# Interleaved stack rows with six copies a batch, a reordered set-up, and projections one batch ahead

## The edit

- The stacks' rows are interleaved: element row k of a group lies at partition 4k + r, with r the kind of part (0 to 2), so that one transfer of 256 KB carries a whole part. A batch has 6 transfers in place of 24. The score matmuls read 31 rows in place of 24, and 32 in place of 25 with the shift; rows r = 3 are filled with 0 in `q_stack` and -1 in `k_stack`, by transfers that ScalarE issues from two small tiles which GpSimd fills; the memset of the whole `k_stack` goes.
- Set-up: the weights' parts, the values' parts and the lambdas are waited for apart; the weights are split first, the lambdas within the first step, and the fills of `v_aug` write only the columns that nothing else writes.
- Projections, transposes and copies move one step later: one batch ahead of the scores. Only batch 0 is projected, and batch 1 transposed, ahead of the first step. The waits that guard shared banks move with them.

```diff
@@ -239,11 +239,12 @@
 
 
 
-    ROWS = 3 * HS
+
+    ROWS = 4 * HS - 1
     SLOTS = 12
-    SETUP = 25
+    LAMBDAS = 9
     TINY = 1e-18
-    STACK_IN = 16 * 3 * UNITS
+    STACK_IN = 16 * 3
...
@@ -305,13 +306,19 @@
     y_bank, m_bank, n_bank = banks[3][:, 0, :], banks[3][:, 1, :], banks[1][:, 1, :]
 
     weights_in = sem("weights_in")
+    vw_in = sem("vw_in")
+    cw_in = sem("cw_in")
     lam_loaded = sem("lam_loaded")
     setup_pool = sem("setup_pool")
     setup_dve = sem("setup_dve")
     lam_exp = sem("lam_exp")
     lam_set = sem("lam_set")
     consts_ready = sem("consts_ready")
-    stack_set = sem("stack_set")
+    fills_ready = sem("fills_ready")
+    stack_set = [sem(f"stack_set{i}") for i in range(4)]
+    v_set = sem("v_set")
+    w_ready = sem("w_ready")
+    vw_ready = sem("vw_ready")
...
+    zero_rows, minus_rows = probs[0][:, 0, 0, :], probs[1][:, 0, 0, :]
...
@@ -388,35 +396,30 @@
         def _(sp):
             for i, name in enumerate(("q1_w", "q2_w", "k1_w", "k2_w")):
                 sp.dma_start(w_raw[:, i, :], t[name]).then_inc(weights_in, 16)
-            sp.dma_start(x_in[0][:], x_t[0]).then_inc(x_in_loaded[0], 16)
-            sp.dma_start(vw[:].rearrange("p h d -> p (h d)"), t["v_w"]).then_inc(weights_in, 16)
-            sp.dma_start(cw[:], t["c_w"].rearrange("(k p) n -> p k n", p=P)).then_inc(weights_in, 16)
+                if i == 1:
+                    sp.dma_start(x_in[0][:], x_t[0]).then_inc(x_in_loaded[0], 16)
+            sp.dma_start(vw[:].rearrange("p h d -> p (h d)"), t["v_w"]).then_inc(vw_in, 16)
+            sp.dma_start(x_in[1][:], x_t[1]).then_inc(x_in_loaded[1], 16)
+            sp.dma_start(cw[:], t["c_w"].rearrange("(k p) n -> p k n", p=P)).then_inc(cw_in, 16)
             for i, lam in enumerate(t["lambdas"]):
                 row = lam.rearrange("(o h) d -> o (h d)", o=1)
                 sp.dma_start(lam_in[:, i, :], row.broadcast_to([P, H * HS])).then_inc(lam_loaded, 16)
-            sp.dma_start(x_in[1][:], x_t[1]).then_inc(x_in_loaded[1], 16)
+
             def spread_high(n, j):
 
                 sp.wait_ge(part_hi_done, 2 * n + j + 1)
                 wait(sp, exp_ready, 2 * SLOTS * (n - 3))
-                if j == 1 and n < 4:
-                    sp.wait_ge(stack_set, n + 1)
                 stack = (q_stack, k_stack)[j][n % 4]
                 for r in ((0, 2), (0, 1))[j]:
-                    for u in range(UNITS):
-                        at = 32 * u + HS * r
-                        sp.dma_start(stack[at:at + HS].bitcast(F32), part_hi[j][32 * u:32 * u + 32].bitcast(F32)
-                                     ).then_inc(stack_in[j][n % 4], 16)
+                    sp.dma_start(stack[r:P:4].bitcast(F32), part_hi[j][:].bitcast(F32)
+                                 ).then_inc(stack_in[j][n % 4], 16)
 
             def spread_low(n, j):
 
                 sp.wait_ge(part_done, 2 * n + j + 1)
                 wait(sp, exp_ready, 2 * SLOTS * (n - 3))
                 stack, r = (q_stack, k_stack)[j][n % 4], (1, 2)[j]
-                for u in range(UNITS):
-                    at = 32 * u + HS * r
-                    sp.dma_start(stack[at:at + HS].bitcast(F32), part_lo[j][32 * u:32 * u + 32].bitcast(F32)
-                                 ).then_inc(stack_in[j][n % 4], 16)
+                sp.dma_start(stack[r:P:4].bitcast(F32), part_lo[j][:].bitcast(F32)).then_inc(stack_in[j][n % 4], 16)
 
             def load_weights(e):
 
@@ -431,12 +434,11 @@
                 sp.dma_start(t["w_parts"][e][:, :, 0:HID], fw_hi[:].bitcast(F32)).then_inc(fw_stored, 16)
                 sp.dma_start(t["w_parts"][e][:, :, HID:2 * HID], fw_lo[:]).then_inc(fw_stored, 16)
 
-            for n in range(2):
-                for j in range(2):
-                    spread_high(n, j)
-                    spread_low(n, j)
-                sp.wait_ge(xT_ready, n + 1)
-                sp.dma_start(x_in[n][:], x_t[n + 2]).then_inc(x_in_loaded[n], 16)
+            sp.wait_ge(xT_ready, 1)
+            sp.dma_start(x_in[0][:], x_t[2]).then_inc(x_in_loaded[0], 16)
+            for j in range(2):
+                spread_high(0, j)
+                spread_low(0, j)
             for i in range(B + 4):
                 for s in range(SLOTS):
                     if s == 0 and i == 0:
@@ -461,13 +463,13 @@
                         sp.dma_start(t["x1"][:, NQT * n:NQT * n + NQT, :], row_of(n)[:, 0]).then_inc(x1_stored, 16)
                     if s == 4 and split_at(i) is not None:
                         store_weights(split_at(i))
-                    if s == 4 and live(i + 4):
-                        sp.wait_ge(xT_ready, i + 3)
-                        sp.dma_start(x_in[i % 2][:], x_t[i + 4]).then_inc(x_in_loaded[i % 2], 16)
-                    if s == 5 and live(i + 2):
+                    if s == 4 and live(i + 3):
+                        sp.wait_ge(xT_ready, i + 2)
+                        sp.dma_start(x_in[(i + 1) % 2][:], x_t[i + 3]).then_inc(x_in_loaded[(i + 1) % 2], 16)
+                    if s == 5 and live(i + 1):
                         for j in range(2):
-                            spread_high(i + 2, j)
-                            spread_low(i + 2, j)
+                            spread_high(i + 1, j)
+                            spread_low(i + 1, j)
             sp.wait_ge(x1_stored, 16 * B)
             sp.wait_ge(fw_stored, 32 * NE)
 
@@ -476,6 +478,8 @@
             nc.gpsimd.memset(ident[:], 0.0).then_inc(setup_pool, 1)
             nc.gpsimd.memset(causal[:], 0.0).then_inc(setup_pool, 1)
             nc.gpsimd.memset(neg_half[:], -0.5).then_inc(setup_pool, 1)
+            nc.gpsimd.memset(zero_rows, 0.0).then_inc(fills_ready, 1)
+            nc.gpsimd.memset(minus_rows, -1.0).then_inc(fills_ready, 1)
             pool.wait_ge(setup_pool, 3)
             nc.gpsimd.affine_select(out=ident[:], in_=ident[:], compare_op=ALU.not_equal, fill=1.0,
                                     base=0, pattern=[[-1, P]], channel_multiplier=1).then_inc(setup_pool, 1)
@@ -483,8 +487,6 @@
                                     base=0, pattern=[[-1, P]], channel_multiplier=1).then_inc(setup_pool, 1)
             pool.wait_ge(setup_pool, 5)
             nc.gpsimd.tensor_copy(ident_bf[:], ident[:]).then_inc(consts_ready, 1)
-            for i in range(4):
-                nc.gpsimd.memset(k_stack[i][:].bitcast(F32), -1.0).then_inc(stack_set, 1)
             route.set_up_pool(pool)
 
             def split_weights(e, k):
@@ -579,8 +581,11 @@
 
         @block.scalar
         def _(act):
-            act.wait_ge(setup_dve, SETUP)
-            nc.scalar.activation(lam_sum[:], lam_sum[:], ACT.Exp).then_inc(lam_exp, 1)
+            act.wait_ge(fills_ready, 2)
+
+            def fill_stack(i):
+                act.dma_start(q_stack[i][3:P:4].bitcast(F32), zero_rows).then_inc(stack_set[i], 16)
+                act.dma_start(k_stack[i][3:P:4].bitcast(F32), minus_rows).then_inc(stack_set[i], 16)
 
             def high_x(n):
                 act.wait_ge(xT_ready, n + 1)
@@ -662,15 +667,24 @@
                 nc.scalar.activation(xrt[:], y_bank[:, 0:NQT * P], ACT.Copy).then_inc(rx_saved, 1)
 
             for n in range(2):
-                high_x(n)
-                high_part(n, 0)
-                save_v(n)
-                high_part(n, 1)
-            high_x(2)
+                fill_stack(n)
+            high_x(0)
+            high_part(0, 0)
+            save_v(0)
+            high_part(0, 1)
+            high_x(1)
+            for i in range(2, 4):
+                fill_stack(i)
             for i in range(B + 4):
                 for s in range(SLOTS):
+                    if s == 0 and i == 1:
+                        for k in range(4):
+                            act.wait_ge(stack_set[k], 32)
                     if live(i - 1):
                         exponential(i - 1, s)
+                    if s == 3 and i == 0:
+                        act.wait_ge(setup_dve, LAMBDAS)
+                        nc.scalar.activation(lam_sum[:], lam_sum[:], ACT.Exp).then_inc(lam_exp, 1)
                     if s == 0 and live(i - 2):
                         save_y(i - 2, 2)
                     if s == 1 and live(i - 1):
@@ -679,22 +693,22 @@
                         save_y(i - 2, 3)
                     if s == 2 and live(i - 1):
                         send_shift(i - 1, 1)
-                    if s == 3 and live(i + 2):
-                        save_v(i + 2)
-                    if s == 4 and live(i + 2):
-                        high_part(i + 2, 0)
+                    if s == 3 and live(i + 1):
+                        save_v(i + 1)
+                    if s == 4 and live(i + 1):
+                        high_part(i + 1, 0)
                     if s == 4 and live(i - 2):
                         square_den(i - 2)
-                    if s == 5 and live(i + 2):
-                        high_part(i + 2, 1)
+                    if s == 5 and live(i + 1):
+                        high_part(i + 1, 1)
```

(165 more changed lines are left out.)

## What the kernel has to compute

```python
q1, q2, k1, k2 = heads(q1_w, 8), heads(q2_w, 8), heads(k1_w, 8), heads(k2_w, 8)
v = heads(v_w, 16)
att1 = softmax(where(causal, q1 @ k1.T * scale, -inf))
att2 = softmax(where(causal, q2 @ k2.T * scale, -inf))
lam = exp(sum(lambda_q1 * lambda_k1, -1)) - exp(sum(lambda_q2 * lambda_k2, -1)) + LAMBDA_INIT
y = (att1 - lam * att2) @ v
y = (y - mean(y)) / sqrt(var(y) + EPS) * (1 - LAMBDA_INIT)
x = layernorm(x + y @ c_w)
logits = x @ gate_w + gate_b
top_w, top_i = top_k(logits, 2)
combine = softmax(top_w) spread over top_i
out = sum_e combine[e] * (gelu(x @ w1[e] + b1[e]) @ w2[e] + b2[e])
out = out + gelu(x @ ws1 + bs1) @ ws2 + bs2
x = layernorm(x + out)
```

## Where the time went without the edit

| what | value |
|---|---|
| time, median of 3 runs (lowest, highest) | 1497.32 us (1493.37, 1499.99) |
| time of the profiled execution | 1494.36 us |
| its span | 1492.6 us |
| PE, DVE, ACT, POOL busy over the span | 1262.9, 1071.2, 953.1, 908.7 us |
| PE busy in 0:40, 40:80, 80:120, 120:160 us | 10.27, 18.65, 32.68, 35.18 us |
| granted TensorE clock in the same stretches | 0.90, 0.50, 0.62, 0.87 |
| PE busy in 160:400, 400:700, 700:980 us | 220.70 of 240, 273.07 of 300, 252.62 of 280 us |
| granted clock in these three | 0.91 in each |
| busy share of the DMA engines in these three | 0.53, 0.54, 0.45 |

### One profiled run, no edit

How to read it: one execution, slowest core, us unless ns; L and a number is a source line. 1 busy time by engine, 2 the same in 40 slices (tenths; PEclk the granted TensorE clock), 3 DMA queues, 4 the chain that set the end, 5 groups by cost and what they waited for, 6 DMA issues and landing times. The chain is left out here.

```text
span 1492.6 us, 31773 instructions
## 1 busy us (share of the span) xinstructions
PE 1262.9 (85%) x10601; PEld 841.2 (56%) x10601; DVE 1071.2 (72%) x2409; ACT 953.1 (64%) x1484; POOL 908.7 (61%) x1448
## 2 busy tenths in 40 slices
PE   2478989989989989998899998983399999999974
PEld 2244555655555555555555555542277777777643
DVE  4256877787797797697698698641566666667897
ACT  1035776666676676576677666551288887878776
POOL 2014656558867867767777867766404555565576
PEclk9558989989999898899899899785699999999998
DMA  3546563645545663544645544001355666664453
GB/s 56 68 63 79 93 96 92 81 100 88 107 100 93 114 88 101 95 90 106 97 104 100 105 79 80 22 18 43 113 192 201 214 240 222 225 234 152 128 155 106
DMA packets 114154, 169.44 MB, mean 114 GB/s; under 512 B 16101, under 2 KB 64151, under 8 KB 108874
## 3 DMA queue, kind: packets, MB, share of 16 engines
q1 hardware_dynamic: 103626, 149.43, 44.7%
q0 software_dynamic: 9088, 16.94, 4.1%
q10 hardware_dynamic: 1280, 1.05, 0.4%
HBM read 78.83 MB, written 38.97 MB: 79 GB/s over the span
## 5 line engine op out<-in xcount | busy, mean ns | idle before, releaser
L778 DVE TENSOR_REDUCE maxima<-pair 128x2 f32<-128x512 f32 (+1 forms) x768 | 492.9, 683 | 166.2 <-PE pair L971 163.6
L635 ACT ACTIVATE probs<-pair 128x1024 f32<-128x1024 f32 x384 | 392.5, 1022 | 128.8 <-PE pair L960 124.4
L503 POOL TENSOR_SCALAR_AFFINE_SELECT probs<-probs 128x512 f32<-128x512 f32 (+1 forms) x384 | 301.5, 792 | 270.7 <-ACT probs L635 267.4
L952 PE MATMUL pair<-k_stack,q_stack 24*128 24x256 f32 (+1 forms) x2048 | 234.0, 326 | 82.6 <-DVE maxima L778 33.5
L952 PEld LDWEIGHTS pair<-k_stack,q_stack 24*128 24x128 f32 x2048 | 161.1, 201 | 196.0 <-DVE maxima L778 114.4
L1365 POOL DMA_INDIRECT y_dram<-y_row,xin x156 | 154.0, 987 | 153.2 <-DVE y_row L1511 114.0
L960 PE MATMUL pair<-q_stack,k_stack 25*128 25x128 f32 (+1 forms) x2048 | 234.7, 330 | 3.9 <-ACT probs L635 3.9
L1546 DVE TENSOR_TENSOR h_lo<-h,h_hi 128x512 fp32r<-128x512 f32 x220 | 164.8, 753 | 86.2 <-ACT h_hi L1428 86.0
L1010 PE MATMUL pair<-probs,v_aug 128*32 128x512 f32 (+1 forms) x2048 | 217.7, 548 | 0.0
L971 PE MATMUL pair<-causal,ident_bf 128*128 128x256 bf16 (+1 forms) x768 | 192.6, 336 | 0.0
L960 PEld LDWEIGHTS pair<-q_stack,k_stack 25*128 25x128 f32 x2048 | 160.5, 205 | 8.1 <-ACT probs L635 4.3
(11 more groups left out here) (204 smaller groups left out, 2457.7 us busy)
## 6 DMA issues: line engine op xcount, KB each, us to landing
w_block<-w_dram SPq DMA_DIRECT2D x39, 1024.0 KB, 5.0
q_stack<-part_hi SPq DMA_DIRECT2D x256, 64.0 KB
k_stack<-part_hi SPq DMA_DIRECT2D x256, 64.0 KB
xin<-xs_dram SPq DMA_DIRECT2D x39, 260.0 KB, 4.6
q_stack<-part_lo SPq DMA_DIRECT2D x128, 64.0 KB
k_stack<-part_lo SPq DMA_DIRECT2D x128, 64.0 KB
w_block<-y_dram SPq DMA_DIRECT2D x16, 512.0 KB, 4.2
w_dram<-fw_hi SPq DMA_DIRECT2D x9, 512.0 KB, 3.2
```

The costliest lines, as they stand in the source:

```text
L503: nc.gpsimd.affine_select(out=v, in_=v, compare_op=ALU.is_ge, fill=0.0, base=0, pattern=[[0, v.shape[1]], [1, P]], channel_multiplier=-1). ...
L635: nc.scalar.activation(probs[s // 6][:, s % 6].rearrange("p b q -> p (b q)"), exp_pair[:].rearrange("p b q -> p (b q)"), ACT.Exp, scale=SC ...
L778: nc.vector.reduce_max(dst, src, AX.X).then_inc(max_done, 1)
L952: mm(max_bank[(c + b) % 3][:, a * w:(a + 1) * w], q[r, g, at:at + P], k[r, g, m * T:m * T + w], start=(a == 0), stop=False, skip_group_che ...
```

## A guess before measuring

TensorE was taken to bound attention (91 to 93% busy), a chain of casts, projections and copies the start. Start -24, lambda work +3, weight-splitting batches +3, shift-row waits -3: -21 us, so 1476 us, range 1457 to 1497.

## Measured

The edit saved 5.7% of the run time.

The changed kernel takes 1408.56 us (median of 4 runs, 1407.9 to 1415.83) against 1495.46 us before (4 runs): a ratio of 0.9426, 95% interval 0.9387 to 0.9465, or about 87 us less. The spans of the two profiled executions are 1492.6 and 1406.2 us, 86.4 us apart.

A forecast was written before the change was run, and what follows sets the result against it.

The forecast's parts named there:

- The start: Ahead of the first score: earlier weight casts and six copies in place of 24 start the scores some 24 us earlier.
- The first batch: Lambda work, now placed between the first maxima, costs about 3 us.
- The steady stretch: Attention's later batches: no arithmetic goes; 3 us lost in nine weight-splitting batches, 3 us back from TensorE's shift-row waits.
- Landing in time: Copies must land within their own batch: issued by 423, landed by 430 us, just ahead of its end; 3 us added.
- The other side: Wide copies take as long as narrow ones; first scores of 31 batches wait some 4 us each, about 1600 us; slower 0.13.

## Afterwards

### Why the prediction was wrong

I had forecast 1476 us, range 1457 to 1497, and the kernel took 1408.56. The direction was right, the size not: 21 us against 87.

**The main cause of the outcome is the placing of the copied rows.** A transfer of 64 KB into eight partitions in a row kept the DMA engines busy about twice as long per packet as the same transfer into every fourth partition: 173 against 84 ns for 2 KB in the median. With the rows' places changed (and with them the 31 and 32 rows that the scores read and a fill of four tiles), but still 24 transfers a batch, the old set-up and projections two batches ahead, the kernel took 1431.45 us, ratio 0.9576 (0.9532 to 0.9621): 62 of the 87 us. Making six transfers of the 24, still without the rest, brought 1417.91 us, ratio 0.9511 (0.9466 to 0.9556). What is left, the new set-up with the depth of one batch, is worth the last 9 us. The Trainium skill ("SBUF — State Buffer", section "Door 1: The DMA port swizzle") gives the likely reason: eight partitions in a row lie behind two of 16 DMA ports, every fourth of 32 behind eight. The halved packet times go the same way; no record here names a packet's port, so the ports are argued and the effect of the places is shown.

Point by point:

- **The start: right in mechanism, a little small.** I gave the earlier first score 24 us; it came 29.4 us earlier (20.14 against 49.59 us). By the single kernels' timelines, the rows' places gave 9.3 us of it, fewer transfers 10.7, and the set-up 9.4: with rows and six copies alone the first score ran at 29.54. There the way from the first projection to the first score took 11.8 us (17.79 to 29.54) and with the whole change 12.4 (7.75 to 20.14), so all of the last 9.4 us is the earlier first projection, and moving the second batch's projections behind the first score brought nothing once the copies were fast.
- **The first batch: missed.** I charged 3 us for the lambda work placed into it. Instead the batch got 9.4 us shorter. In the kernel before TensorE had waited 9.61 us in it for a load of x that SyncE issued only behind 24 copies and that landed 17.9 us after its issue (2.4 us is the median after the change). A similar wait of 10.45 us stood ahead of the first score.
- **The steady stretch: the step that failed.** I set it at zero: no arithmetic goes, 3 us lost in nine batches, 3 us won back from waits for shift rows. It gave 46.3 us: 900.7 us became 854.4. I had the two numbers that showed it: 25.0 us of waits for a transfer of only 16 KB, and DMA engines 53% busy at 96 GB/s, with 1.5 MB a batch to move inside 29 us. At the 54 to 71 GB/s of the start that fills most of a batch, and a small transfer behind it lands late: one issued at 294.05 us released TensorE only at 302.24. I gave the wider copies 3 of these 25 us. The rows' places took away all of them, 27.5 us over all of attention, and with the waits went most of the time at the lower clock.
- **The clock: not in the sum at all.** TensorE's granted clock was 0.91 in the steady stretches, and I took that as given; it became 0.97, since the lower of its two levels (1.2 and 2.4 GHz) held for 53.0 us between the second and the last batch and not for 146.6. That is where most of the body's gain lies: of the 42.1 us gained in this part, TensorE's idle time gave 7.3 (the shift rows' 25.0 us went, other waits grew) and its busy time for the same products about 35. Of the nine waits for shift rows between 100 and 950 us, the eight of 2.5 us and more each had 10.2 us at the lower level that began within 1.4 us of the wait's end. With such waits put back into the changed kernel (nine of 3.3 us, 30.0 us in all) it took 37.5 us more, the body grew by 34.9 us, and the half-clock time rose by 32 us; with seven waits of 1 us it took 6.5 us more, and half-clock time rose by 3 us. So waits for shift rows account for most of the body's gain, their own length and a part of the clock's loss with it. The Trainium skill ("TensorE: Matmul & The Clock Gate", section "HAM oscillation — how this bites in real kernels") describes a clock that falls when TensorE keeps waiting for transfers between bursts; the 3.3 us waits here agree with it. Not settled is why the kernel before had another 61 us at the lower level beyond what those waits brought back: its low stretches at the waits lasted 10.2 us, those in the test 3.4 or 6.8, and others came without such a wait.
- **Landing in time: right, with more room.** I expected the six copies to land just ahead of the batch's end, with 3 us lost in the batches in which weights are split. TensorE waited for a stack copy only once, 6.1 us at the start; all later ones landed 1.2 to 10.3 us ahead of the first score that reads them. The 3 us did not show.
- **The other side: did not happen.** The fear that wide copies move no faster than narrow ones, at about 1600 us, fell with the same cause: they land 2.7 to 3.6 us after their issue in the median.
- **The late start as a cause of the low clock: tested and dropped.** With the first score of the changed kernel held back to 50.42 us it took 1438.46 us, 29.9 more, the length of the delay alone. Both kernels ran their first scores at the lower level, for about 40 us, so a wait there had no high clock to lose.

### What to carry to other kernels

When a small transfer is waited for and the DMA engines are half busy at a low rate, ask which partitions the large ones write: the time of a packet of known size, compared with that of other kinds of transfer of the same kernel (here 2,080-byte packets took 85 ns while those of 2,048 bytes took 173), shows the loss before any change. Price such a change by every wait that stands behind the queue, and by the granted clock, and not by the bytes alone. And count what is behind a long row of issues on one queue: two waits of TensorE of some 10 us each were for a load that stood in line behind the copies. Last, read the clock from the durations of a matmul that recurs, and not from the clock row alone, where a trace starts without clock records.

### What the runs showed of the hardware

- The places of a transfer's rows in SBUF set its speed: eight partitions in a row 173 ns for a packet of 2 KB, every fourth 84 ns, same size and number. The slow copies also held up others: shift rows that TensorE waited for in the nine waits arrived 6.8 to 9.9 us after their issue, against 2.1 us where they were sent late beside fast copies, and the mean of the 512-byte packets of SyncE's queue fell from 35.9 to 28.5 ns.
- A transfer of 256 KB costs SyncE no longer to issue than one of 64 KB (about 0.6 against 0.67 us), so 24 transfers in place of six took 17 us of the queue in place of about 4.
- Waits of TensorE of 3.3 us inside dense work cost about a sixth more than their length (34.9 us for 30.0), those of 1 us nothing more (3.3 us for 7.3); a single wait of 30.4 us ahead of the first score, with the lower level on both sides of it, cost only its length.
- The clock fell at the wait: the first matmul after each of eight waits of 2.5 to 4.2 us, and of nine of 3.3 or 3.4 us, lay within 1.6 us of the start of a stretch at the lower level, of 10.2 us in the first set and of 3.4 or 6.8 us in the second. Eight waits of 0.85 to 1.1 us had none.
- The first scores ran at the lower level: the clock rose 41.5 us after the first score in the changed kernel and, but for 3.4 us, 40.4 us after it with the first score held back; in the kernel before it took 57.3 us, and why is open.
- Matmuls that contract over 31 or 32 rows take as long as those over 24 or 25 (275 to 277 ns in the median).
